# Spectral-norm order, a moved value projection, paired narrow steps and a split last tile in an attention and mixture-of-experts kernel

## The chip, the cores and the metric

The kernel runs on the 8 cores of one Trainium2 chip, one program on all of them. The metric is the device time in microseconds of the slowest core. No core talks to another: four cores share one batch entry, and core r of the four takes every fourth query row of it.

## The reference

```python
x = x + attention(layernorm(x))      # 16 heads of 16, causal; W_qkv and W_proj spectrally normed
x = x + moe(layernorm(x))            # 8 experts, top 2, and a shared one (two half experts here)
x = x + gate(layernorm(x))           # x * softplus(x W1) * sum(B * C)
x = x + moe(layernorm(x))

def sn_dense(x, W, u, sigma_param):
    v = W @ u;    v = v / norm(v)
    u2 = W.T @ v; u2 = u2 / norm(u2)
    sigma = einsum('c,cd,d->', v, W, u2)
    return x @ (sigma_param[0] / sigma * W)
```

x is 2 x 2048 x 256 in float32. A core has 512 query rows and up to 2048 keys. The scale of W_qkv enters the kernel only as a scale of the exponential's argument (squared, with 1/sqrt(16)) and as a factor on the values; the scale of W_proj enters only as a factor on W_proj, together with that of W_qkv.

## The kernel before

Each engine has its program written out by hand, with semaphores between them; nothing reorders the work.

**Start and prologue (0 to 73 us).** The rows are normed, transposed and projected to queries, keys and values, chunk by chunk of 512 keys. Each product of full precision is three products of split halves (`three`, L1054 to L1056). Softmax needs the maximum of each query row first: a list `STREAM` of items walks group by group (4 groups of 4 heads) over blocks of 128 queries by 512 keys. `max_item` (L1177) multiplies one block into one of three PSUM banks (`RING`), and VectorE takes its maximum (`take_max`: L1505 with a mask, L1508 without). An item waits until the maximum three items earlier is done. Items 20 to 27 are `pair` items: they multiply the difference of two key chunks (L1145 to L1147), ScalarE takes its positive part into `above` (L919), and VectorE adds it to a third product (L1494), so that one maximum serves two blocks. Items 28 to 31 are masked blocks of the last chunk. Item 32 opens group 1, and 41 items (`PROLOGUE`) lie ahead of the attention steps; between the last of them TensorE runs idle products (`fill`, L1273). After item 33 of the list comes a "turn": the maxima of group 0 are transposed and written by a DMA of ScalarE into the queries' last row (`transposed_max`, L935 and L937).

**The two spectral norms** are woven into these items. `back_piece` (L1121) multiplies a vector into the weights, `BACK_AT` puts four pieces after items 15 to 18 and four after items 28 to 31. ScalarE squares and sums the result (`sum_squares`, L865, L866), TensorE adds over the partitions (`norm_sums`, L1127, L1128, after the items in `SUM_AT`), ScalarE copies (L870), GpSimd takes powers and products (`scale`, L745 to L749), and VectorE makes `exp_scale` (L1472), for which the first exponential waits. W_qkv comes first before, W_proj second. Between `scale(0)` and `scale(1)` GpSimd has 14 short memsets (L754 to L761), and after `scale(1)` it makes `wph` (L768).

**The values of the last key chunk** are projected in two halves by `project_values`, twelve products each, ahead of items 20 and 24; ScalarE copies each half out (`values_out`, L839) among the pairs.

**Attention steps (73.5 to about 190 us).** 72 steps k: 16 per group for groups 0 to 2, then 24 shorter ones for the last. Step k computes `scores` for 128 keys (L1200, or L1197 once a step is narrow enough for both head pairs to share two banks: `joined`, from the ninth step of a group), ScalarE takes the exponential into one of three `pr` buffers (L964, L959), GpSimd masks it (L776), and `values` multiplies it with the values in plain float32 in four column tiles of 32 (L1221; L1224 for the last group), `LAG` = 2 steps behind. Each step also runs its share of maxima items of the next groups. In the last group two steps share one buffer, and `values_behind` issues two steps' values together on every second step.

**Experts (190 us to the end).** Four phases of ten experts over 256 tokens each: `up`, an elementwise part, `down` into a PSUM bank (two tiles of 128 tokens side by side), and `add_expert` on VectorE (L1683), which adds both tiles to x. `down(u)` runs two experts behind `up`; GpSimd makes the low halves it needs (L811). After the last `add_expert` SyncE stores 256 rows (L654).

Of the kernel before, what the change touches and what calls it, by code (L numbers as in the profile page):

```python
# [6 lines left out]
P = 128  # L7
B, N, D = 2, 2048, 256
# [4 lines left out]
KC = D // P  # L13
CH = 512
TPC = CH // P
QT = QN // P
KCH = N // CH
KT = N // P
EXP = 8
NE = 10  # L20
# [17 lines left out]
NG = H // HPG  # L38
# [39 lines left out]
NFIRST = FIRST + len(LATE)  # L78
# [11 lines left out]
AHEAD = 8  # L90
# [9 lines left out]

BACK = [(0, k, cols) for k in range(KC) for cols in ((0, CH), (CH, 3 * D))] + [(1, g, (0, D)) for g in range(NG)]
BACK_AT = dict(zip((15, 16, 17, 18, 28, 29, 30, 31), range(len(BACK))))
SUM_AT = {21: 0, 36: 1}
SCALE_AT = 30

# [66 lines left out]
def joined(k):  # L174
    return step_cols(k)[0] >= STEPS[k][3] - MINW
# [5 lines left out]
    return lo <= QB * j < hi  # L181


def prob_place(k):

    if k < LAST0:
        return k % PRING, 0
    t = k - LAST0
    return t // 2 % PRING, t % 2 * HALF - STEPS[k][2]


def prob_free(k):

    if k < LAST0:
        return k - PRING + 1
    t = k - LAST0
    return LAST0 - PRING + t // 2 + 1 if t < 2 * PRING else k - 2 * PRING + 1


def values_behind(k):  # L200

    if k < LAST0:
        return [k - LAG] if k >= LAG else []
    return [k - LAG - 1, k - LAG] if (k - LAST0) % 2 else []


def masks_through(k):
# [55 lines left out]
def build(nc, xk_in, xq_in, krow_in, live_in, wqkv_in, uqkv_in, sqkv_in, wproj_in, uproj_in, sproj_in,  # L263
# [11 lines left out]
    with ctx:  # L275
# [3 lines left out]
        def sem(name):  # L279
            return ctx.enter_context(nc.semaphore(name))  # L280
# [142 lines left out]
        for e in (7, 8, 0, 1):  # L423
# [62 lines left out]
        s_out = sem("s_out")  # L486
# [20 lines left out]
        def src_tiles(n):  # L507
            if n < NSEQ:
                t = x if SEQ[n] == "q" else xs[xs_of[n]]
                return [t[:, i, :] for i in range(TPC)]  # L510
            return [x[:, HT * half_of[n] + i, :] for i in range(HT)]

        @block.sync
        def _(sp):
# [134 lines left out]
            for e in range(7, NE):  # L649
                load_expert(e)  # L650

            for c in range(2):
                sp.wait_ge(s_acc, (2 + c) * NE + NE)
                sp.dma_start(out[c * HALF:(c + 1) * HALF, :].rearrange("(t p) d -> p t d", p=P),  # L654
                             x[:, c * HT:(c + 1) * HT, :]).then_inc(s_out, 16)
            sp.wait_ge(s_out, 32)

        @block.gpsimd
        def _(pool):
# [81 lines left out]

            def scale(i):

                pool.wait_ge(s_sg, i + 1)
                pool.tensor_tensor(pw[:, 2 * i:2 * i + 2], sg[:, 2 * i:2 * i + 2], pexp[:, :], ALU.pow).then_inc(s_pw, 1)  # L745
                pool.wait_ge(s_pw, 2 * i + 1)
                pool.tensor_tensor(rs[:, i:i + 1], pw[:, 2 * i:2 * i + 1], pw[:, 2 * i + 1:2 * i + 2], ALU.mult).then_inc(s_pw, 1)
                pool.wait_ge(s_pw, 2 * i + 2)
                pool.tensor_tensor(scl[:, i:i + 1], rs[:, i:i + 1], sp_in[:, i:i + 1], ALU.mult).then_inc(s_scl, 1)  # L749
# [64 lines left out]
        def _(act):  # L814
# [44 lines left out]
            def sum_squares(i):  # L859

                act.wait_ge(s_back, i + 1)
                if i == 0:
                    act.wait_ge(s_vr, 1)
                parts_ = slice(0, KC) if i == 0 else slice(KC, KC + NG)
                act.activation(vsq[:, parts_], vr[:, parts_], ACT.Square, accum_out=vs[:, i:i + 1])  # L865
                act.activation(sig_row[i], sig_row[i], ACT.Square, accum_out=us[:, i:i + 1]).then_inc(s_us, 1)  # L866

            def sums_copy(i):
                act.wait_ge(s_sum, i + 1)
                act.activation(sg[:, 2 * i:2 * i + 2], sig_ps[:, 2 * i:2 * i + 2], ACT.Copy).then_inc(s_sg, 1)  # L870

            def projection_high(n):
                act.wait_ge(s_w[n], 16)
# [177 lines left out]
        def _(pe):  # L1051
# [73 lines left out]
            def norm_sums(i):  # L1125
                pe.wait_ge(s_us, i + 1)
                pe.matmul(sig_ps[:, 2 * i:2 * i + 1], ones[:, :], vs[:, i:i + 1], start=True, stop=True)  # L1127
                pe.matmul(sig_ps[:, 2 * i + 1:2 * i + 2], ones[0:1, :], us[:, i:i + 1], start=True, stop=True).then_inc(s_sum, 1)  # L1128

            def pair(i, psum):  # L1130
                h, s, low, high = PAIRS[i]
# [75 lines left out]
            def values(k):  # L1207
                g, j, lo, end = STEPS[k]
                w0, _ = step_cols(k)
                i, shift = prob_place(k)  # L1210
                if masked(k):
                    pe.wait_ge(s_msk, masks_through(k))
                else:
                    pe.wait_ge(s_ex2, 2 * k + 2)
                if j == 0 and g > 0 and k != LAST0:
                    pe.wait_ge(s_oc, g)
                for h in range(HPG):
                    lhs = vt[:, j, VW * (HPG * g + h):VW * (HPG * g + h) + 32]
                    rows = slice(32 * h, 32 * h + 32)
                    if g < NG - 1:  # L1220
                        mm = pe.matmul(po[rows, w0:CH], lhs, pr[i][:, h, w0:CH], start=(j == 0), stop=(j == KT - 1))  # L1221
# [149 lines left out]
            def down(u):  # L1371
                ph, e = divmod(u, NE)
                pe.wait_ge(s_hlo, u + 1)
                if u >= 2:
                    pe.wait_ge(s_acc, u - 1)
                if e == EXP:
                    pe.wait_ge(s_gts, ph + 1)
                    pe.wait_ge(s_b2l, 1)
                for t in range(HT):
                    ts = slice(t * P, (t + 1) * P)  # L1380
                    o = py[u % 2][:, t * D:(t + 1) * D]
                    if e == EXP:
                        pe.matmul(o, gate_t[ph % 2][0:BROWS, ts], b2[0:BROWS, :], start=True, stop=False)
                    for kk in range(KC):
                        mm = three(o, hh[u % HRING][0][:, kk, ts], hh[u % HRING][1][:, kk, ts], whi[e][:, 2, kk, :], wlo[e][:, 2, kk, :],
                                   kk == 0 and e != EXP, kk == KC - 1)
                mm.then_inc(s_y, 1)


# [42 lines left out]
        def _(dve):  # L1432
# [35 lines left out]


            def exp_scale_of():  # L1470
                dve.wait_ge(s_scl, 1)
# [202 lines left out]

            def add_expert(u):
                ph, e = divmod(u, NE)
                dve.wait_ge(s_y, u + 1)
                dve.wait_ge(s_gate, ph + 1)
                if u > 0:
                    dve.wait_ge(s_acc, u)  # L1680
                for t in range(HT):
                    xs_ = x[:, HT * (ph % 2) + t, :]
                    i = dve.scalar_tensor_tensor(xs_, py[u % 2][:, t * D:(t + 1) * D], gate[ph % 2][:, t, e:e + 1], xs_, ALU.mult, ALU.add)  # L1683
                i.then_inc(s_acc, 1)

            def gate_inputs(c):
# [181 lines left out]
```

## Time and profile before

| | before |
|---|---|
| median of 3 runs | 389.78 us (388.85 to 391.01) |
| the profiled execution, its own time | 388.56 us |
| its span, slowest core | 386.8 us (cores: 385.6 to 386.8) |
| PE busy in the span | 372.3 us, 96% |
| DVE busy | 271.3 us, 70% |
| ACT busy | 221.6 us, 57% |
| POOL busy | 163.5 us, 42% |
| granted TensorE clock, mean of each core | 0.996 to 1.000 |

PE is TensorE, PEld its weight loads, DVE VectorE, ACT ScalarE, POOL GpSimd, SP SyncE. Busy time is not critical time: the chain of work that ended last follows each piece back to what released it. In the chain a product's piece is the time until the next could start; in the timeline the same product has its modelled duration, which overlaps the next.

### The profile page before, as it was taken

The numbers are of one execution on the slowest core, as the hardware profiler recorded it, in microseconds if no ns is written. First come the engines' busy times: TensorE is split into PE (matmuls) and PEld (weight loads), VectorE is DVE, ScalarE is ACT, GpSimd is POOL, SyncE is SP. The second block draws the span as 40 slices with busy tenths as digits, with TensorE's granted clock in tenths as the row PEclk, the third lists the DMA queues.
The fourth block names the chain that finished last, engine by engine and source line by source line (L and its number), as shares of the span: only waits on it lengthen the run. The fifth ranks groups of instructions, "written<-read, shape, count | busy, mean of one in ns | idle before, by whom it ended". The sixth has DMA issues, their size and how long they took to land.

```text
span 386.8 us, 7587 instructions; the slowest of 8 cores (385.6 to 386.8 us)
## 1 busy us (share of the span) xinstructions
PE 372.3 (96%) x2816; PEld 299.9 (78%) x2818; DVE 271.3 (70%) x643; ACT 221.6 (57%) x397; POOL 163.5 (42%) x242
## 2 busy tenths in 40 slices
PE   6898999999999999998999999999999999999996
PEld 6677655555555565465598999999999999999996
DVE  5885756988898898654358786668947688475443
ACT  1685554477677778778856744456345464443331
POOL 4659932434324624640358690140442314322231
PEclk9999999999999999999999999999999999999999
DMA  7859688299220002040083000000000000000000
GB/s 183 252 197 256 189 168 150 72 225 244 59 80 19 3 7 77 3 164 2 3 200 143 2 2 1 2 0 2 3 1 2 2 0 2 3 27 2 0 3 27
DMA packets 12416, 26.80 MB, mean 69 GB/s; under 512 B 3181, under 2 KB 5080, under 8 KB 11992
## 3 DMA queue, kind: packets, MB, share of 16 engines
q1 hardware_dynamic: 11494, 25.71, 25.0%
q10 hardware_dynamic: 886, 0.61, 0.7%
q8 instruction: 22, 0.36, 0.4%
q14 instruction: 14, 0.11, 0.1%
HBM read 20.09 MB, written 5.78 MB: 67 GB/s over the span
## 4 chain that ended last, share of the span: by engine, by line
PE 80%; DVE 9%; ACT 5%; issue 2%; DMA 2%; POOL 1%; ACTq 0%; DVEq 0%; POOLq 0%
PE ps L1054 10%; PE ps L1055 10%; PE ps L1056 10%; PE bank L1177 8%; PE bank L1221 6%; PE bank L1054 6%; PE bank L1055 6%; PE bank L1056 5%; PE ps L1197 5%; DVE part L1508 4%; PE ps L1200 3%; PE bank L1224 2%; ACT pr L959 2%; DMA x<-xq_in 2%; PE ps L1121 1%
## 5 line engine op out<-in xcount | busy, mean ns | idle before, releaser
L1054 PE MATMUL ps<-xtf,whi 128*128 128x256 f32 x320 | 91.2, 285 | 1.0 <-DVE hf L1763 1.0
L1055 PE MATMUL ps<-xtf,whi 128*128 128x256 f32 x320 | 90.5, 283 | 0.0
L1056 PE MATMUL ps<-xtf,w_lo 128*128 128x256 f32 x320 | 90.5, 283 | 0.0
L811 POOL TENSOR_TENSOR hh<-hf,hh 128x512 fp32r<-128x512 f32 x30 | 39.4, 1313 | 103.8 <-ACT hh L1030 103.8
L1030 ACT ACTIVATE hh<-hf 128x512 fp32r<-128x512 f32 x40 | 25.3, 633 | 65.6 <-DVE hf L1763 65.5
L1054 PEld LDWEIGHTS ps<-xtf,whi 128*128 128x128 f32 x320 | 61.2, 191 | 1.8 <-POOL w_lo L689 1.0
L1177 PE MATMUL bank<-kp,qp 97*128 97x512 f32 x144 | 59.1, 435 | 2.4 <-DVE part L1508 1.1
L1055 PEld LDWEIGHTS ps<-xtf,whi 128*128 128x128 f32 x320 | 61.2, 191 | 0.0
L1056 PEld LDWEIGHTS ps<-xtf,w_lo 128*128 128x128 f32 x320 | 61.2, 191 | 0.0
L1763 DVE SCALAR_TENSOR_TENSOR hf<-ps,b,sil 128x256 f32<-128x256 f32 x80 | 35.0, 478 | 33.9 <-PE ps L1056 20.8
L1508 DVE TENSOR_REDUCE part<-bank 128x1 f32<-128x512 f32 x84 | 53.2, 684 | 6.6 <-PE bank L1177 6.2
L964 ACT ACTIVATE pr<-ps,exp_scale 128x1024 f32<-128x1024 f32 (+7 forms) x48 | 41.8, 924 | 14.1 <-PE ps L1200 14.1
L689 POOL TENSOR_TENSOR w_lo<-w_raw,whi 128x256 fp32r<-128x256 f32 x60 | 45.5, 781 | 5.4 <-ACT whi L832 5.2
L776 POOL TENSOR_SCALAR_AFFINE_SELECT pr<-pr 128x128 f32<-128x128 f32 x64 | 20.9, 329 | 59.4 <-ACT pr L964 37.1
L1054 PE MATMUL bank<-whi,hh 128*128 128x256 f32 x160 | 45.9, 287 | 0.0
L959 ACT ACTIVATE pr<-ps,exp_scale 128x1024 f32<-128x1024 f32 (+7 forms) x48 | 37.2, 800 | 14.5 <-PE ps L1197 14.4
L1177 PEld LDWEIGHTS bank<-kp,qp 97*128 97x128 f32 x144 | 26.3, 189 | 24.7 <-DVE part L1508 13.5
L1055 PE MATMUL bank<-w_lo,hh 128*128 128x256 f32 x160 | 45.3, 283 | 0.0
L1056 PE MATMUL bank<-whi,hh 128*128 128x256 f32 x160 | 45.2, 283 | 0.0
L1683 DVE SCALAR_TENSOR_TENSOR x<-bank,gate,x 128x256 f32<-128x256 f32 x80 | 34.8, 476 | 14.7 <-PE bank L1056 14.7
L1505 DVE CUSTOM_DVE_ANT_0 bank<-bank,mask_max 128x512 f32<-128x512 f32 x60 | 40.4, 712 | 5.0 <-PE bank L1177 4.7
L1020 ACT ACTIVATE sil<-ps,b 128x256 f32<-128x256 f32 x80 | 33.3, 467 | 17.3 <-PE ps L1056 17.1
(234 smaller groups left out, 715.3 us busy)
## 6 DMA issues: line engine op xcount, KB each, us to landing
w_raw<-wffn_in SPq DMA_DIRECT2D x10, 768.0 KB, 7.6
k_split<-kst SPq DMA_DIRECT2D x8, 512.0 KB, 4.9
kp<-k_split SPq DMA_DIRECT2D x6, 512.0 KB, 15.0
xs<-xk_in SPq DMA_DIRECT2D x3, 512.0 KB, 11.3
qp<-q_split SPq DMA_DIRECT2D x24, 64.0 KB, 4.5
kp<-k_split SPq DMA_DIRECT2D x12, 128.0 KB, 5.2
kp<-k_split SPq DMA_DIRECT2D x3, 384.0 KB, 9.6
q_split<-kst SPq DMA_DIRECT2D x2, 512.0 KB, 3.7
```

The costliest lines, as they stand in the source:

```text
L689: pool.tensor_tensor(piece_of(wlo, wd_lo, piece), piece_of(wraw, wd_raw, piece), piece_of(whi, wd_hi, piece).bitcast(f32), ALU.subtract).t ...
L811: pool.tensor_tensor(hh[u % HRING][1][:, :, :], hf[u % 2][:, :, :], hh[u % HRING][0][:, :, :].bitcast(f32), ALU.subtract).then_inc(s_hlo, 1)
L959: act.activation(pr[i][:, :, w0 + shift:end + shift], both[:, :, w0 - end + MINW:MINW], ACT.Exp, scale=exp_scale[:, 0:1]).then_inc(s_ex2, 2)
L964: act.activation(pr[i][:, 2 * r:2 * r + 2, w0:CH], ps2[r][:, :, w0:CH], ACT.Exp, scale=exp_scale[:, 0:1]).then_inc(s_ex2, 1)
L1054: pe.matmul(out_ap, lh, rh, start=start, stop=False)
L1055: pe.matmul(out_ap, lh, rl, start=False, stop=False)
L1056: return pe.matmul(out_ap, ll, rh, start=False, stop=stop)
L1177: pe.matmul(psum[:, :], qp[g % RING][0:MROW, query_place(h), s * P:(s + 1) * P], kp[0:MROW, (HPG * g + h) // 2, c * CH:(c + 1) * CH], star ...
L1505: dve.tensor_tensor_reduce(out=ring[i % RING][:, :], in0=ring[i % RING][:, :], in1=mask_max[:, :], scale=1.0, scalar=-3e38, op0=ALU.add, o ...
L1508: dve.tensor_reduce(part[g % 2][:, h, s, c:c + 1], ring[i % RING][:, :], AX.X, ALU.max).then_inc(s_mx, 1)
L1683: i = dve.scalar_tensor_tensor(xs_, py[u % 2][:, t * D:(t + 1) * D], gate[ph % 2][:, t, e:e + 1], xs_, ALU.mult, ALU.add)
L1763: i = dve.scalar_tensor_tensor(hf[u % 2][:, k, :], ps2[u % 2][:, 1, k * HALF:(k + 1) * HALF], b13[:, 1, KC * e + k:KC * e + k + 1], sil[u ...
```

## The change

1. **The norms change places.** `BACK` lists the four pieces of W_proj first and the four of W_qkv second, at the same items; `NORMS = (1, 0)` maps the first and second pass of `sum_squares`, `norm_sums`, `sums_copy` and `scale` onto W_proj and W_qkv. The second `norm_sums` goes from item 36 to item 34, right behind the turn. The first W_qkv piece waits until the first sums are copied out, since both use one PSUM tile. GpSimd's 14 memsets wait for the last piece. `exp_scale` is made behind the maximum of item 40 in place of item 30.
2. **Half a value projection moves** from ahead of item 24 to ahead of item 32; ScalarE copies it out behind the second `sum_squares`.
3. **Group 0's narrow steps go in twos.** Steps 8 to 15 share `pr` buffers pairwise, and their `values` are issued two at a time on odd steps, as in the last group.
4. **The last tiles apart.** The last `down` puts its second tile into the other PSUM bank, which it may touch only when expert 38's add is done; the first tile's add starts as soon as that tile is complete, and the last 256 rows are stored by two DMAs of 128 rows each.

```diff
-BACK = [(0, k, cols) for k in range(KC) for cols in ((0, CH), (CH, 3 * D))] + [(1, g, (0, D)) for g in range(NG)]
+BACK = [(1, g, (0, D)) for g in range(NG)] + [(0, k, cols) for k in range(KC) for cols in ((0, CH), (CH, 3 * D))]
+NORMS = (1, 0)
-SUM_AT = {21: 0, 36: 1}
-SCALE_AT = 30
+SUM_AT = {21: 0, NFIRST + 2: 1}
+SCALE_AT = NFIRST + AHEAD
...
+def halved(k):
+    return k >= LAST0 or (joined(k) and STEPS[k][0] == 0)
...
 def values_behind(k):
-    if k < LAST0:
-        return [k - LAG] if k >= LAG else []
-    return [k - LAG - 1, k - LAG] if (k - LAST0) % 2 else []
+    if k >= NSTEP or halved(k):
+        return [k - LAG - 1, k - LAG] if k % 2 else []
+    return [k - LAG] if k >= LAG else []
...
+        def down_ps(u, t):
+            return py[(u + (t if u == NU - 1 else 0)) % 2][:, t * D:(t + 1) * D]
...
             scale(0)
+            pool.wait_ge(s_back, 2)
             pool.memset(rden[:, :], 1.0).then_inc(s_pconst, 1)
...
-                if i in (2, 5):
-                    values_out(KCH - 1, i // 3)
+                if i == 2:
+                    values_out(KCH - 1, 0)
...
             sum_squares(1)
+            values_out(KCH - 1, 1)
             transposed_max(STREAM.index((0, "turn")))
             sums_copy(1)
...
+                if i == NG:
+                    pe.wait_ge(s_sg, 1)
...
-            last_values = {taken: 0, taken + 4: 1}
+            last_values = {taken: 0, NFIRST: 1}
...
+                    o = down_ps(u, t)
+                    if u == NU - 1 and t == 1:
+                        pe.wait_ge(s_acc, u)
...
+                    if u == NU - 1:
+                        dve.wait_ge(s_y if t else s_y0, NU if t else 1)
...
+            sp.wait_ge(s_acc, NU - NE)
+            sp.dma_start(out[0:HALF, :].rearrange("(t p) d -> p t d", p=P), x[:, 0:HT, :]).then_inc(s_out, 16)
+            for t in range(HT, QT):
+                if t == HT:
+                    sp.wait_ge(s_acc0, 1)
+                else:
+                    sp.wait_ge(s_acc, NU)
+                sp.dma_start(out[t * P:(t + 1) * P, :], x[:, t, :]).then_inc(s_out, 16)
```

## Rows read from the trace of the kernel before

**Rows 1.** The page, part 4: shares of the chain that ended last, by engine.

```profile
PE 80%; DVE 9%; ACT 5%; issue 2%; DMA 2%; POOL 1%; ACTq 0%; DVEq 0%; POOLq 0%
```

**Rows 2.** Busy time of each engine in group 0's steps 8 to 15 (x: instructions).

```profile
92.70:104.10 11.40, 11.40 (x100) 6.13 (x96) 9.13 (x24) 7.40 (x14) 5.40 (x12) 1.00 0.50 101
```

**Rows 3.** The chain that ended last, 44 to 80 us: start, us, what.

```profile
52.07 0.95 PE ps L1121 x2
...
53.45 0.52 PE ps L1121 x2
...
54.40 0.12 PE ps L1054
...
60.24 0.36 PE ps L1054
...
68.16 0.52 PE ps L1121 x2
...
71.36 0.31 PE ps L1128 x2
...
72.26 5.51 DVE part L1508 x9
...
78.97 0.41 PE ps L1200 x2
```

**Rows 4.** Timeline, 54 to 80 us, ACT, POOL and DVE: start, us, instruction.

```profile
54.22 0.78 ACT L866 ACTIVATE ps<-ps 1x768 f32<-1x768 f32 x1
...
59.49 0.61 ACT L839 ACTIVATE vt<-ps 128x512 f32<-128x512 f32 x1
...
61.28 0.53 POOL L754 MEMSET rden<- 128x512 f32 x1
...
68.04 0.21 DVE L1472 TENSOR_SCALAR exp_scale<-scl 128x1 f32<-128x1 f32 x1
...
69.28 0.70 DVE L1505 CUSTOM_DVE_ANT_0 bank<-bank,mask_max 128x512 f32<-128x512 f32 x1
...
71.95 0.70 POOL L745 TENSOR_TENSOR pw<-sg,pexp 128x2 f32<-128x2 f32 x1 [8.94 <-ACT sg L870]
...
74.41 4.02 ACT L964 ACTIVATE pr<-ps,exp_scale 128x1024 f32<-128x1024 f32 x4 [2.54 <-PE ps L1200]
```

**Rows 5.** The chain that ended last, 88 to 112 us, same columns as rows 3.

```profile
95.89 0.62 PE bank L1221 x8
96.51 0.43 PE bank L1177
...
97.13 0.23 PE bank L1177
...
97.78 0.57 PE bank L1221 x8
...
99.07 0.52 PE bank L1221 x8
...
105.78 3.17 DVE part L1508 x5
```

**Rows 6.** The chain that ended last, 168 to 184 us: a pair of last-group steps.

```profile
170.19 0.95 PE bank L1224 x16
```

**Rows 7.** Timeline, 374 to 387 us: the last two adds, a product, the store.

```profile
381.74 0.88 DVE L1683 SCALAR_TENSOR_TENSOR x<-bank,gate,x 128x256 f32<-128x256 f32 x2 [0.82 <-PE bank L1056]
...
382.40 0.28 PE L1054 MATMUL bank<-whi,hh 128*128 128x256 f32 x1
...
383.31 0.88 DVE L1683 SCALAR_TENSOR_TENSOR x<-bank,gate,x 128x256 f32<-128x256 f32 x2 [0.70 <-PE bank L1056]
384.22 0.39 SPq L654 DMA_DIRECT2D x_out<-x  x1
```

**Rows 8.** DMA issues: count, KB each, median us from issue to landing.

```profile
x_out<-x SPq DMA_DIRECT2D x2, 256.0 KB, 2.2
...
qp<-mneg_t ACTq DMA_DIRECT2D x4, 8.0 KB, 2.0
```

More of the change, by code:

```diff
@@ L181, in masked, with prob_turn @@
     return lo <= QB * j < hi
+def halved(k):
+    return k >= LAST0 or (joined(k) and STEPS[k][0] == 0)
+def prob_turn(k):
+    return sum(not halved(i) or i % 2 == 0 for i in range(k + 1)) - 1
 def prob_place(k):
-    if k < LAST0:
-        return k % PRING, 0
-    t = k - LAST0
-    return t // 2 % PRING, t % 2 * HALF - STEPS[k][2]
+    _, j, _, hi = STEPS[k]
+    return prob_turn(k) % PRING, j % 2 * HALF - (hi - HALF) if halved(k) else 0
 def prob_free(k):
[L194 to L197, printed above, removed]
+    j = STEPS[k][1]
+    return max(i + 1 for i in range(k) if prob_place(i)[0] == prob_place(k)[0] and prob_turn(i) < prob_turn(k)
+               and (not halved(i) or not halved(k) or (STEPS[i][1] - j) % 2 == 0))
 def values_behind(k):
-    if k < LAST0:
-        return [k - LAG] if k >= LAG else []
-    return [k - LAG - 1, k - LAG] if (k - LAST0) % 2 else []
+    if k >= NSTEP or halved(k):
+        return [k - LAG - 1, k - LAG] if k % 2 else []
+    return [k - LAG] if k >= LAG else []
 def masks_through(k):
@@ L485, in build @@
             sem(n) for n in ("s_dp", "s_dz", "s_dbc", "s_dab", "s_de", "s_dl", "s_dr", "s_dx"))
-        s_out = sem("s_out")
+        s_out, s_y0, s_acc0 = sem("s_out"), sem("s_y0"), sem("s_acc0")
         s_b2z, s_b2, s_b2h, s_b2l, s_gth = (sem(n) for n in ("s_b2z", "s_b2", "s_b2h", "s_b2l", "s_gth"))
@@ L650, in _ @@
                 load_expert(e)
[L652 to L656, printed above, removed]
+            sp.wait_ge(s_acc, NU - NE)
[6 more added lines that the diff above has]
+                sp.dma_start(out[t * P:(t + 1) * P, :], x[:, t, :]).then_inc(s_out, 16)
+            sp.wait_ge(s_out, 3 * 16)
         @block.gpsimd
@@ L742, in scale @@
             def scale(i):
+                w = NORMS[i]
                 pool.wait_ge(s_sg, i + 1)
-                pool.tensor_tensor(pw[:, 2 * i:2 * i + 2], sg[:, 2 * i:2 * i + 2], pexp[:, :], ALU.pow).then_inc(s_pw, 1)
+                pool.tensor_tensor(pw[:, 2 * w:2 * w + 2], sg[:, 2 * w:2 * w + 2], pexp[:, :], ALU.pow).then_inc(s_pw, 1)
                 pool.wait_ge(s_pw, 2 * i + 1)
-                pool.tensor_tensor(rs[:, i:i + 1], pw[:, 2 * i:2 * i + 1], pw[:, 2 * i + 1:2 * i + 2], ALU.mult).then_inc(s_pw, 1)
+                pool.tensor_tensor(rs[:, w:w + 1], pw[:, 2 * w:2 * w + 1], pw[:, 2 * w + 1:2 * w + 2], ALU.mult).then_inc(s_pw, 1)
                 pool.wait_ge(s_pw, 2 * i + 2)
-                pool.tensor_tensor(scl[:, i:i + 1], rs[:, i:i + 1], sp_in[:, i:i + 1], ALU.mult).then_inc(s_scl, 1)
+                pool.tensor_tensor(scl[:, w:w + 1], rs[:, w:w + 1], sp_in[:, w:w + 1], ALU.mult).then_inc(s_scl, 1)
             pool.wait_ge(s_sigma, 2 * 16)
@@ L863, in sum_squares @@
                     act.wait_ge(s_vr, 1)
-                parts_ = slice(0, KC) if i == 0 else slice(KC, KC + NG)
-                act.activation(vsq[:, parts_], vr[:, parts_], ACT.Square, accum_out=vs[:, i:i + 1])
-                act.activation(sig_row[i], sig_row[i], ACT.Square, accum_out=us[:, i:i + 1]).then_inc(s_us, 1)
+                w = NORMS[i]
+                parts_ = slice(0, KC) if w == 0 else slice(KC, KC + NG)
+                act.activation(vsq[:, parts_], vr[:, parts_], ACT.Square, accum_out=vs[:, w:w + 1])
+                act.activation(sig_row[w], sig_row[w], ACT.Square, accum_out=us[:, w:w + 1]).then_inc(s_us, 1)
             def sums_copy(i):
                 act.wait_ge(s_sum, i + 1)
-                act.activation(sg[:, 2 * i:2 * i + 2], sig_ps[:, 2 * i:2 * i + 2], ACT.Copy).then_inc(s_sg, 1)
+                w = NORMS[i]
+                act.activation(sg[:, 2 * w:2 * w + 2], sig_ps[:, 2 * w:2 * w + 2], ACT.Copy).then_inc(s_sg, 1)
             def projection_high(n):
@@ L1125, in norm_sums @@
             def norm_sums(i):
+                w = NORMS[i]
                 pe.wait_ge(s_us, i + 1)
-                pe.matmul(sig_ps[:, 2 * i:2 * i + 1], ones[:, :], vs[:, i:i + 1], start=True, stop=True)
-                pe.matmul(sig_ps[:, 2 * i + 1:2 * i + 2], ones[0:1, :], us[:, i:i + 1], start=True, stop=True).then_inc(s_sum, 1)
+                pe.matmul(sig_ps[:, 2 * w:2 * w + 1], ones[:, :], vs[:, w:w + 1], start=True, stop=True)
+                pe.matmul(sig_ps[:, 2 * w + 1:2 * w + 2], ones[0:1, :], us[:, w:w + 1], start=True, stop=True).then_inc(s_sum, 1)
             def pair(i, psum):
@@ L1220, in values @@
                     if g < NG - 1:
-                        mm = pe.matmul(po[rows, w0:CH], lhs, pr[i][:, h, w0:CH], start=(j == 0), stop=(j == KT - 1))
+                        mm = pe.matmul(po[rows, w0:CH], lhs, pr[i][:, h, w0 + shift:CH + shift], start=(j == 0), stop=(j == KT - 1))
                     else:
@@ L1380, in down @@
                     ts = slice(t * P, (t + 1) * P)
-                    o = py[u % 2][:, t * D:(t + 1) * D]
+                    o = down_ps(u, t)
+                    if u == NU - 1 and t == 1:
+                        pe.wait_ge(s_acc, u)
                     if e == EXP:
@@ L1386, in down @@
                                    kk == 0 and e != EXP, kk == KC - 1)
+                    if u == NU - 1 and t == 0:
+                        mm.then_inc(s_y0, 1)
                 mm.then_inc(s_y, 1)
@@ L1470, in exp_scale_of @@
             def exp_scale_of():
-                dve.wait_ge(s_scl, 1)
+                dve.wait_ge(s_scl, NORMS.index(0) + 1)
                 dve.tensor_scalar(exp_scale[:, :], scl[:, 0:1], scl[:, 0:1], HD ** -0.5, ALU.mult, ALU.mult).then_inc(s_scale, 1)
@@ L1676, in add_expert @@
                 ph, e = divmod(u, NE)
-                dve.wait_ge(s_y, u + 1)
+                if u < NU - 1:
+                    dve.wait_ge(s_y, u + 1)
                 dve.wait_ge(s_gate, ph + 1)
@@ L1682, in add_expert @@
                     xs_ = x[:, HT * (ph % 2) + t, :]
-                    i = dve.scalar_tensor_tensor(xs_, py[u % 2][:, t * D:(t + 1) * D], gate[ph % 2][:, t, e:e + 1], xs_, ALU.mult, ALU.add)
+                    if u == NU - 1:
+                        dve.wait_ge(s_y if t else s_y0, NU if t else 1)
+                    i = dve.scalar_tensor_tensor(xs_, down_ps(u, t), gate[ph % 2][:, t, e:e + 1], xs_, ALU.mult, ALU.add)
+                    if u == NU - 1 and t == 0:
+                        i.then_inc(s_acc0, 1)
                 i.then_inc(s_acc, 1)
```

## The prediction, made before the changed kernel was run

> **What bounds the kernel now.** I read the page's chain first: 80% of it is TensorE, 9% VectorE, 5% ScalarE [rows 1]. So an edit is worth what it takes off TensorE's own line, or off the short stretches where another engine is late. Then I read the three places that the change touches, each in its own view. (a) The prologue, in the chain from 44 to 80 us: TensorE follows itself up to 72.26 us, and then nine plain maxima of VectorE are the chain for 5.51 us [rows 3]. There the reader sees that moving TensorE's work ahead of 72.26 pays only if VectorE starts those maxima earlier. (b) Group 0's narrow steps, in the busy time by stretch: TensorE is busy in 11.40 of 11.40 us, VectorE in 9.13, ScalarE in 7.40 [rows 2]. TensorE alone bounds them. (c) The tail, in the timeline: last product, two adds, store [rows 7].
>
> **Part 1, the norms, and part 2, the moved half projection; these go together.** A W_qkv pass is two wide pieces of 0.95 us and two of 0.52, 2.94 us in all; a W_proj pass is four of 0.52, 2.08 us [rows 3]. The swap takes 0.86 us out of the first pass, which ends about 53.1 instead of 53.97, and puts it into the second. TensorE's total is unchanged. The half projection, twelve products at 0.12 or 1.44 us [rows 3], moves from 60.24 to behind the second pass. At 60.24 TensorE had stood idle for about 0.3 us and its first product took 0.36 instead of 0.12, because the copy of the first half out of PSUM, 0.61 us, had only begun at 59.49 [rows 3, 4]. That wait of about 0.5 us goes, and with it the 1.44 us. Pairs 4 to 7 then run at 59.1 to 62.0. They now follow each other at the pace of their copies and of VectorE (0.6 to 0.7 us each), so I leave 0.3 us of new waits there. Item 28 starts near 62.1 instead of 64.9. Four items (0.43 each after a piece) and the W_qkv pieces, 4.6 us together, put the last piece's end at 66.7, before at 68.16 + 0.52 = 68.68 [rows 3]. Then come a fill and the half projection: item 32 starts near 68.4 and not 68.7.
>
> VectorE's first masked maximum of group 1, at 69.28 before [rows 4], thus starts at about 68.95, after an idle stretch. But the second sums now stand ahead of the third of these items, not after the fourth. The norm products (0.12 and 0.31 us [rows 3]) and a fill delay it to 70.8. Two masked maxima at 0.70 [rows 4] end at 72.2, where the nine plain ones begin: before, 72.26. The gain of the earlier prologue is almost all used up: the norm sums stood before the fifth item and now stand before the third, and cost VectorE a gap in either place. Best case, with no such gap, is 0.7 us earlier; worst, TensorE loses its lead in the pairs, and it is 0.5 us later.
>
> **The first exponential.** `exp_scale` took 0.21 us at 68.04 and nobody waited; the first exponential started at 74.41, released by its scores [rows 4]. Now it is made behind item 40's maximum: 72.2 plus four maxima at 0.61 (5.51/9 [rows 3]) plus 0.21 gives 74.85, 0.45 us later. What waits for it is ScalarE alone, and on it step 2's scores. The first four exponentials take 4.02 us [rows 4], so the second pair ends at 78.87 and step 2's second scores may start then; in the chain they started at 78.97 [rows 3]. The delay is just covered. If the cover fails, each tenth counts in full. The path of the scale itself has room: last piece 66.7, Square over 768 columns 0.78 with its accumulator read about 1.2 [rows 4], sums at 69.9, a copy behind the turn's copy and DMA issue near 70.8, power and two products about 1.3 us from there (the power is 0.70 [rows 4]): scale at 72.2, 2.4 us ahead of its use. The 14 memsets of GpSimd (the first 0.53, all about 1.7 us [rows 4]) move to 66.7 to 68.5, ahead of the second scale but done before its sums come: no cost. They stood in an idle stretch of VectorE before and stand in one again. The new wait for the first sums' copy ahead of the first W_qkv piece is met 3 us early. I take 0 for parts 1 and 2, from 0.7 us of gain to 0.5 of loss.
>
> **Part 3, group 0's twos.** Between values and the float32-rounded products TensorE loses time. The item behind values takes 0.43, one behind another product 0.23 [rows 5]: 0.20 us on leaving. Values of 256 and 224 columns cost 0.57 and 0.52 alone [rows 5], 1.09 together; the last group's joined pair of the same widths takes 0.95 [rows 6]: 0.14 us on entering. A removed burst saves 0.34 us. Steps 8 to 15 had eight bursts and have four, so 1.36 us. What could eat it: on an even step TensorE runs scores and items only, about 1 us, and comes to the next scores sooner. They wait for the exponential two steps back, started before the long burst, so it is done; ScalarE's 4.0 us of idle time in the stretch and VectorE's 2.3 [rows 2] exceed 1.36. The pr buffers come free no later, except that step 10 needs values 6, which are now issued in step 9 and so before it. Step 16 needs group 1's maxima row, whose DMA takes 2.0 us [rows 8] and has some 0.2 us of room left; that and the ring of three may cost a tenth. Behind step 16 VectorE is the chain again for 3.17 us [rows 5], but its maxima are fed by TensorE, had gaps before it, and shift with it. I take 1.3 us, from 0 to 1.4.
>
> The Trainium skill, page "TensorEngine Tiling (Array Packing)", section "Key Properties", says that a change of the tiling mode drains TensorE. The values here are in 32-column tiles and the scores are not, so by that rule what is paid per change is saved per removed change; the trace agrees, at 0.20 us on leaving.
>
> **Part 4, the last tiles.** The last down's second tile ran from 382.40 [rows 7]. Now the second tile goes into the bank that expert 38's add still reads. That add runs 381.74 to 382.62 [rows 7], so the second tile starts near 382.68, 0.28 us late, and with its unhidden weight load ends about 383.65 instead of just before 383.31. The first tile's add (0.44, half of 0.88 [rows 7]) is then done beside it. The last add starts at 383.7 and takes 0.48: 384.18, before 384.19. What is won is lost by the wait. Left is the smaller store. The nearest rows are 2.2 us for 256 KB and 2.0 for 8 KB [rows 8]; 128 KB lies nearer the first: 0.1 us. Bounds: 0.5 + 0.2 if the wait cost nothing, and a loss of 0.1 if the two stores hinder each other. I take 0.1.
>
> The Trainium skill, page "DMA: Bandwidth & Descriptors", section "Anatomy of one DMA", gives a fixed 2.0 us and a term of bytes over 436 GB/s for GpSimd's path. By it halving 256 KB would save an estimated 0.3 us, not 0.1, and the sum would be 0.2 us lower.
>
> **The sum.** 0 + 1.3 + 0.1 = 1.4 us of gain. Against the profiled execution's own 388.56 us (span 386.8 and 1.8 around it) this is 387.2. That execution lies 1.2 us below the median of the three runs, 389.78. I put the gain against the median: 388.4 us, 0.36% less. A measurement of this kernel can tell 0.5%, about 1.95 us, from no change; the forecast is inside that.
>
> **The rivals.**
> - All of it pays: the prologue by 0.7 (VectorE fed without a gap, the scale in time), the twos by 1.4, the tail by 0.5 to 0.7. For it: TensorE stood idle in the prologue at 60.2, and the same order of values already works in the last group. Against: the wait on expert 38's add in the tail, and exp_scale behind item 40. Sum 2.7: 387.1. Chance 0.23.
> - The twos do not do what they say: burst and pause alternate, scores or maxima wait on even steps, and TensorE's saved 1.36 us turn into waits for ScalarE or the ring. For it: three ring banks only, and VectorE at 9.13 of 11.40 us [rows 2]. Against: both have more idle time than is saved. Sum 0.1: 389.7. Chance 0.17.
> - Slower: the scale arrives late. It is made last in the prologue, through ScalarE (behind value copy, turn and DMA issue), GpSimd and VectorE in turn. Up to a first exponential at 74.8 it is covered; beyond, each microsecond counts. If the chain waits in order at each engine and ends at 78.3, 3.5 us late, less the 1.3 of the twos: 392.0. Against: 2.4 us of room by the count above. Chance 0.06.
>
> **How the numbers follow.** The forecast, with a gain of 0.7 to 1.9 us, has 0.54, the rivals 0.23, 0.17 and 0.06. Faster by over 0.5%: the first rival and 0.02 of the forecast's edge, 0.25. Slower by over 0.5%: the last, 0.06. Within: 0.69. The range goes from 387.0 (the first rival's middle, with its lower half left out) to 390.0 (the second with 0.3 us of loss in the prologue). Left out are 0.12 below and 0.08 above.
>
> **What would show it.** Right: in the chain the nine plain maxima start within 0.3 us of 72.26; the first exponential starts at 74.7 to 75.0 and is released by exp_scale; step 16's scores come 1.1 to 1.4 us sooner behind step 2's than before; bursts in steps 8 to 15 are x16, four of them; the last add ends as long after the last GpSimd split as before, with a gap of about 0.3 us between the last down's tiles. Wrong: idle time on TensorE in steps 8 to 15; a start of the plain maxima well before 72; a first exponential after 75.2; the last two tiles without a gap.

## The result and the profile after

| | before | changed |
|---|---|---|
| median | 389.27 us (18 runs) | 388.10 us (18 runs) |
| ratio of the two | 1 | 0.9966, 95% interval 0.9951 to 0.9980 |
| profiled execution, its own time | 388.56 us | 387.33 us |
| span, slowest core (all cores) | 386.8 us (385.6 to 386.8) | 385.6 us (384.7 to 385.6) |

The change makes the kernel 0.34% faster, between 0.8 and 1.9 us. The forecast was 1.4 us or 0.36%, and 388.4 us. Single runs far above the rest, up to 427 us with the cores of one half of the chip at a lower clock, occur with both kernels; they are left out of the ratios but not out of the medians.

The total came out nearly as forecast. Its terms did not, so the document goes by stretches. Up to step 16, and from the last low half to the last add, the eight cores agree to about 0.05 us, while they differ by a microsecond in when the first norm piece starts. So I read the start of named instructions in each core's timeline, subtract, and take the median of the eight cores. The marks are: the first norm piece (at 48.5 to 49.7 us), the first exponential, the scores of steps 8, 16 and 32, the last low half on GpSimd, the end of the last add, and the end of the span.

| stretch, us, median of 8 cores | before | changed | difference | forecast |
|---|---|---|---|---|
| first norm piece to first exponential | 24.74 | 25.17 | +0.43 | +0.45 |
| first norm piece to step 8 | 43.39 | 43.64 | +0.25 | 0 |
| step 8 to step 16 | 11.00 | 10.30 | -0.70 | -1.3 |
| step 16 to step 32 | 31.38 | 31.35 | -0.03 | 0 |
| last low half (GpSimd, start) to end of last add | 3.96 | 3.93 | -0.03 | 0 |
| end of last add to end of span | 2.62 | 2.17 | -0.45 | -0.1 |
| first norm piece to end of span | 337.13 | 336.21 | -0.92 | -1.4 |

The change loses 0.25 us in the prologue, wins 0.70 in the narrow steps and 0.45 in the last store. The shortest of the eight spans says the same without any marks: 384.6 to 384.9 us in every run of the changed kernel, 385.5 to 385.7 in every run of the kernel before that was made beside no_twos, below.

**Prologue.** The chain that ended last in the changed kernel, from its page's slowest core (start, us, what):

```profile
62.63 0.95 PE ps L1146 x2
...
66.46 0.52 PE ps L1146 x2
...
69.89 0.31 PE ps L1154 x2
...
70.52 0.25 PE bank L1203
...
70.80 0.70 DVE bank L1536
...
72.20 2.34 DVE part L1539 x4
74.54 0.13 DVE exp_scale L1503
...
74.69 2.13 ACT pr L986 x2
...
76.87 0.71 PE ps L1226 x2
```

These lines answer to rows 3. The last W_qkv piece ends at 66.98 (L1146; forecast 66.7). VectorE gets the item behind the norm sums at 70.80 and its plain maxima begin at 72.20: both as forecast, to 0.05 us by the page's times and to 0.15 counted from the first norm piece, which starts at 49.5 on this core and at 49.7 on the one that the forecast was read from. `exp_scale` is on the chain, and so is ScalarE's first step (L986), which was not there before. Step 1's second scores (L1226) wait for it until 76.87, and the items behind them come late too. VectorE's timeline shows it. Before:

```profile
72.26 7.29 DVE L1508 TENSOR_REDUCE part<-bank 128x1 f32<-128x512 f32 x12 [0.23 <-PE bank L1177]
```

Changed:

```profile
74.58 3.07 DVE L1539 TENSOR_REDUCE part<-bank 128x1 f32<-128x512 f32 x5
77.85 0.69 DVE L1539 TENSOR_REDUCE part<-bank 128x1 f32<-128x512 f32 x1 [0.20 <-PE bank L1203]
```

Before, twelve plain maxima follow each other without a gap; changed, VectorE stands idle for 0.20 us ahead of the tenth.

**Narrow steps.** The same view, steps 12 to 16:

```profile
98.31 0.95 PE bank L1247 x16
99.25 0.32 PE ps L1223
...
99.92 0.04 ACT pr L981
99.96 0.55 issue
100.50 0.26 ACT mneg_t L956
...
100.78 0.52 ACTq L958
...
101.42 0.59 ACT pr L981
...
102.06 0.39 PE ps L1223
```

Bursts are x16 as meant. Against rows 5, where TensorE follows TensorE through this stretch, ScalarE is in the chain here: the turn's copy (L956) and its DMA issue of 0.52 us (L958) stand ahead of step 13's exponential, and the scores of step 15 wait for that until 102.06. Before the change, ScalarE had issued the same DMA and then still waited for step 13's scores (its timeline):

```profile
101.12 0.52 ACTq L937 DMA_DIRECT2D qp<-mneg_t  x1
101.76 0.58 ACT L959 ACTIVATE pr<-ps,exp_scale 128x384 f32<-128x384 f32 x1 [0.67 <-PE ps L1197]
```

**Tail.** Timeline, chain and DMA issues of the changed kernel:

```profile
381.57 0.28 PE L1078 MATMUL bank<-whi,hh 128*128 128x256 f32 x1
381.96 0.39 PE L1076 MATMUL bank<-whi,hh 128*128 128x256 f32 x1
...
382.97 0.48 DVE L1717 SCALAR_TENSOR_TENSOR x<-bank,gate,x 128x256 f32<-128x256 f32 x1 [0.50 <-PE bank L1078]
```

```profile
381.03 0.89 DVE x L1717 x2
381.91 0.04 issue
381.96 0.39 PE bank L1076
```

```profile
x_out<-x SPq DMA_DIRECT2D x1, 256.0 KB, 2.2
x_out<-x SPq DMA_DIRECT2D x2, 128.0 KB, 1.8
```

These answer to rows 7 and 8. Between the last down's two tiles TensorE starts nothing from 381.57 to 381.96, where the products otherwise follow each other at 0.12 us: the wait for expert 38's add, 0.27 us; the chain passes from that add to the product. The two stores of 128 rows land in 1.8 us each.

### The profile page after: what moved, and what is told of

It is laid out like the page before. It is cut to its first block, busy times and chain, and to the rows that moved or that the text cites. A ratio compares the mean times of both kernels' runs of the same rounds, so it can differ in the third digit from the quotient of the medians.

```text
span 385.6 us, 7590 instructions; the slowest of 8 cores (384.7 to 385.6 us)
## 1 busy us (share of the span) xinstructions
PE 371.8 (96%) x2818; PEld 300.5 (78%) x2818; DVE 271.5 (70%) x643; ACT 221.9 (58%) x397; POOL 163.8 (42%) x242
## 4 chain that ended last, share of the span: by engine, by line
PE 80%; DVE 9%; ACT 6%; issue 2%; DMA 2%; POOL 1%; ACTq 0%; DVEq 0%; POOLq 0%
PE ps L1076 10%; PE ps L1077 10%; PE ps L1078 10%; PE bank L1203 8%; PE bank L1247 6%; PE bank L1076 6%; PE bank L1077 5%; PE bank L1078 5%; PE ps L1223 4%; DVE part L1539 4%; PE ps L1226 3%; PE bank L1250 2%; ACT pr L981 2%; DMA x<-xq_in 2%; PE ps L1146 1%
## 5 line engine op out<-in xcount | busy, mean ns | idle before, releaser
L986 ACT ACTIVATE pr<-ps,exp_scale 128x1024 f32<-128x1024 f32 (+7 forms) x48 | 41.8, 924 | 14.8 <-PE ps L1226 10.8
L795 POOL TENSOR_SCALAR_AFFINE_SELECT pr<-pr 128x128 f32<-128x128 f32 x64 | 21.0, 330 | 59.0 <-ACT pr L986 37.6
```

What stands on the lines that cost most here:

```text
L986: act.activation(pr[i][:, 2 * r:2 * r + 2, w0:CH], ps2[r][:, :, w0:CH], ACT.Exp, scale=exp_scale[:, 0:1]).then_inc(s_ex2, 1)
```

## The experiments

All are edits of the changed kernel. A verdict on a few tenths of a microsecond cannot come from the whole time, whose interval is 0.15 to 0.4% wide to either side, so each is read in the stretches above. In one set of runs the mean granted clock of the cores was 0.983 to 0.994 instead of 1.0 (turn_later, late_stores, tail6, all_twos), which made the experts' part 0.8 us longer in each (187.9 instead of 187.1 us from the last group's last `values` product to the last low half); stretches that leave this part out are comparable, but for all_twos, where the clock fell in the attention steps too.

| kernel | first norm piece to first exp. | to step 8 | step 8 to 16 | low half to last add's end | last add to end | median us | ratio to before (95%) |
|---|---|---|---|---|---|---|---|
| before | 24.74 | 43.39 | 11.00 | 3.96 | 2.62 | | 1 |
| changed | 25.17 | 43.64 | 10.30 | 3.93 | 2.17 | 388.10 | 0.9966 (0.9951 to 0.9980) |
| no_twos | 25.17 | 43.62 | 11.00 | 3.93 | 2.16 | 390.08 | 1.0009 (0.9974 to 1.0045) |
| norms_back | 24.74 | 43.37 | 10.30 | 3.94 | 2.17 | 388.35 | 0.9968 (0.9941 to 0.9995) |
| one_store | 25.17 | 43.62 | 10.30 | 3.94 | 2.65 | 389.23 | 0.9991 (0.9971 to 1.0012) |
| scale37 | 24.58 | 43.41 | 10.30 | 3.94 | 2.16 | 388.77 | 0.9973 (0.9939 to 1.0007) |
| turn_later | 25.17 | 43.64 | 9.89 | 3.93 | 2.14 | 388.69 | 0.9965 (0.9951 to 0.9979) |
| late_stores | 25.17 | 43.67 | 10.31 | 3.93 | 2.72 | 389.66 | 0.9989 (0.9962 to 1.0015) |
| tail6 | 25.17 | 43.67 | 10.30 | 3.57 | 2.18 | 388.22 | 0.9967 (0.9939 to 0.9996) |
| all_twos | 25.17 | 43.67 | 10.29 | 3.93 | 2.17 | 390.89 | 1.0033 (1.0016 to 1.0049) |
| sums36 | 25.09 | 43.56 | 10.30 | 3.93 | 2.18 | 388.83 | 0.9975 (0.9942 to 1.0008) |
| best_old_norms | 24.74 | 43.36 | 9.90 | 3.57 | 2.16 | 387.82 | 0.9948 (0.9912 to 0.9984) |
| best_all | 24.57 | 43.39 | 9.89 | 3.56 | 2.17 | 387.11 | 0.9904 (0.9868 to 0.9941) |

### Each part undone

**no_twos**

```diff
-    return k >= LAST0 or (joined(k) and STEPS[k][0] == 0)
+    return k >= LAST0
```

> The changed kernel with group 0's values issued step by step again. Counted on each core from the first norm piece (about 49.5 us), the changed kernel's step 16 came 0.45 us sooner than before although its step 8 came 0.27 us later, so I put 0.72 us down to the twos. Theory A (the twos give 0.72 here and nothing is given back later): step 16 comes 0.7 us later than in the changed kernel, and the time is 0.7 us above it. Rival B (the 0.72 is what the later start left of a larger gain, as steps 8 to 15 caught up by themselves): step 16 moves by 0.2 us or less.

Step 8 to 16 takes 11.00 us again, exactly as before the change; theory A holds and B falls. The steps did not catch up by themselves.

**norms_back**

```diff
-BACK = [(1, g, (0, D)) for g in range(NG)] + [(0, k, cols) for k in range(KC) for cols in ((0, CH), (CH, 3 * D))]
-NORMS = (1, 0)
+BACK = [(0, k, cols) for k in range(KC) for cols in ((0, CH), (CH, 3 * D))] + [(1, g, (0, D)) for g in range(NG)]
+NORMS = (0, 1)
...
-SUM_AT = {21: 0, NFIRST + 2: 1}
-SCALE_AT = NFIRST + AHEAD
+SUM_AT = {21: 0, 36: 1}
+SCALE_AT = 30
...
-            pool.wait_ge(s_back, 2)
...
-            last_values = {taken: 0, NFIRST: 1}
+            last_values = {taken: 0, taken + 4: 1}
```

> The changed kernel with the norms, the half value projection and exp_scale where they were before; the twos and the split tail stay. Theory A (the late exp_scale costs more than the removed idle time gives): the first exponential comes 0.42 us sooner after the first norm piece, step 8 about 0.27 us sooner, and the time is 0.3 us under that of the changed kernel. Rival B (the new order helps once the twos are there, since TensorE is ahead by 0.15 us when the steps begin): time 0.1 to 0.5 us above the changed kernel.

The first exponential comes 0.43 us sooner and step 8 0.27 us sooner. Parts 1 and 2 together cost 0.25 to 0.27 us, with the twos or without them. In the whole time this is too little to be seen. The two parts were only undone together, so what each does alone is not shown.

**one_store**

```diff
-            for t in range(HT, QT):
-                if t == HT:
-                    sp.wait_ge(s_acc0, 1)
-                else:
-                    sp.wait_ge(s_acc, NU)
-                sp.dma_start(out[t * P:(t + 1) * P, :], x[:, t, :]).then_inc(s_out, 16)
-            sp.wait_ge(s_out, 3 * 16)
+            sp.wait_ge(s_acc0, 1)
+            sp.wait_ge(s_acc, NU)
+            sp.dma_start(out[HALF:QN, :].rearrange("(t p) d -> p t d", p=P), x[:, HT:QT, :]).then_inc(s_out, 16)
+            sp.wait_ge(s_out, 2 * 16)
```

> The changed kernel with its last 256 rows stored by one DMA behind the last add, the adds and banks as changed. In the changed kernel the span ended 2.15 us behind the last add, before 2.6 us. Theory A (the size of the last DMA is what counts): 2.55 to 2.6 us again, time 0.4 us above the changed kernel. Rival B (the gain is in the adds, the store is as short either way): span end 2.15 us behind the last add, time unchanged.

From the last add to the end it takes 2.65 us: theory A. The adds apart are worth nothing without the store apart. Whether it is the size or the early first store, the next one tells.

**late_stores**

```diff
                 if t == HT:
                     sp.wait_ge(s_acc0, 1)
-                else:
                     sp.wait_ge(s_acc, NU)
```

> The changed kernel with both stores of 128 rows issued only behind the last add, one after the other on SyncE (0.39 us each to issue). Theory A (the time from the last issue to landing depends on that DMA's own size): the span ends 2.15 us behind the second issue's start, so 0.4 us or more later than in the changed kernel. Rival B (what counts is the total data in flight at the end): the same span end as with one DMA of 256 rows, 2.6 us behind the last add.

2.72 us. Both theories gave nearly this total, so the verdict rests on the issues. SyncE's timeline and the landing of the stores in this run:

```profile
385.53 0.82 SPq L670 DMA_DIRECT2D x_out<-x  x2
```

Two issues take 0.82 us, one 0.40, so the second one starts about 0.42 us late, and the stores land in 1.8 us as in the changed kernel (its DMA lines above). 2.72 less 0.42 is 2.30, within 0.15 of the 2.17 of the changed kernel and 0.35 under one_store: the last DMA's own size sets most of it. The first store must be issued before the last add is done; else its issue eats what the size gives.

### The suspected waits, one by one

**scale37**

```diff
-SCALE_AT = NFIRST + AHEAD
+SCALE_AT = NFIRST + 5
```

> The changed kernel with exp_scale behind the maximum of item 37 in place of item 40. The scale was ready on GpSimd at 72.23 us, exp_scale was made at 74.46. Theory A (VectorE's queue alone holds the first exponential back): it comes 0.4 to 0.6 us sooner, now released by its scores, step 8 comes 0.2 to 0.3 us sooner, and the time is 0.25 us lower. Rival B (VectorE is the bound of the first steps anyway): the first exponential is sooner, step 8 is not, and the time is unchanged.

Theory A. The first exponential comes 0.59 us sooner and step 8 0.23 us sooner. ScalarE's and VectorE's timelines of this run (a core whose first norm piece starts 1.9 us later than in the chain above):

```profile
76.03 2.13 ACT L986 ACTIVATE pr<-ps,exp_scale 128x1024 f32<-128x1024 f32 x2 [3.20 <-PE ps L1226]
```

```profile
74.60 0.21 DVE L1503 TENSOR_SCALAR exp_scale<-scl 128x1 f32<-128x1 f32 x1
```

The exponential is released by its scores again (PE L1226), 1.2 us behind `exp_scale`. The place of one 0.2 us instruction in VectorE's queue was the whole cost of parts 1 and 2.

**sums36**

```diff
-SUM_AT = {21: 0, NFIRST + 2: 1}
+SUM_AT = {21: 0, NFIRST + 4: 1}
```

> The changed kernel with the second norm sums behind item 36, where they stood before, instead of item 34; exp_scale stays behind item 40. In the changed kernel VectorE stood idle for 0.39 us ahead of the maximum of item 35 and its plain maxima began 22.5 us after the first norm piece, as before. Theory A (the sums cost VectorE the same gap wherever they stand): the gap moves to item 37, the plain maxima and the first exponential move by less than 0.15 us. Rival B (ahead of item 35 the gap is larger, since VectorE had no lead yet): the first exponential comes 0.3 us or more sooner.

Theory A: the first exponential moves by 0.08 us. VectorE's gap, 0.39 us ahead of item 35 in the changed kernel, stands ahead of item 37 here and is 0.22 us. So the sums do cost VectorE a gap in either place, a slightly smaller one in the later.

**turn_later**

```diff
                 act.activation(mneg_t[:, :], ring[i % RING][0:HPG * QT, 0:P], ACT.Copy).then_inc(s_mts, 1)
+                if g == 1:
+                    return
+                maxima_out(g)
+
+            def maxima_out(g):
                 act.wait_ge(s_mts, g + 1)
                 act.dma_start(qp[g % RING][MROW:ROWS, :, :]...
...
+                if k and (1, "turn") in [STREAM[i] for i in SLOTS[k - 1]]:
+                    maxima_out(1)
```

> The changed kernel with ScalarE's DMA issue of group 1's maxima moved behind the exponential of step 13. In the changed kernel TensorE stood idle ahead of step 15's scores for that exponential, which began 0.67 us late behind the turn's copy and a DMA issue of 0.52 us. Theory A (the issue on ScalarE is what the twos ran into): no wait ahead of step 15's scores, step 16 comes 0.2 to 0.3 us sooner unless the maxima row now lands too late for it. Rival B (the row's landing, 2.0 us, has no room): TensorE waits ahead of step 16 for the DMA instead and the time stays the same or rises by 0.1 to 0.3 us.

Theory A, with more than it expected: step 8 to 16 takes 9.89 us, 0.41 less. The chain of this run, steps 12 to 16 (start, us, what):

```profile
99.86 0.95 PE bank L1254 x16
100.81 0.32 PE ps L1230
101.12 0.11 PE bank L1194
...
101.71 0.24 PE bank L1210
101.95 0.12 PE ps L1230
102.07 0.73 PE bank L1254 x16
102.80 0.32 PE ps L1230
...
104.17 0.52 PE bank L1254 x16
104.69 0.43 PE ps L1233
```

Every piece is TensorE; the maxima row landed in time. The twos are worth 11.00 - 9.89 = 1.11 us now, of the 1.36 that four removed bursts save.

**tail6**

```diff
-            return py[(u + (t if u == NU - 1 else 0)) % 2][:, t * D:(t + 1) * D]
+            return (misc if u == NU - 1 and t == 1 else py[u % 2])[:, t * D:(t + 1) * D]
...
-                    if u == NU - 1 and t == 1:
-                        pe.wait_ge(s_acc, u)
```

> The changed kernel with the second tile of the last down in a third PSUM bank, free by then, and so without the wait on expert 38's add. Theory A (that wait cost what the split of the adds won): no gap between the two tiles, the last add starts 0.35 us sooner after the last GpSimd split, and the time is 0.35 us lower. Rival B (VectorE is busy with the first tile's add until 382.48 us and holds the last one): the gain is 0.3 us at most, or less than 0.1 if products into the new bank are slower.

The last add ends 0.36 us sooner. VectorE's timeline and the end of the chain:

```profile
382.64 2.07 DVE L1714 SCALAR_TENSOR_TENSOR x<-bank,gate,x 128x256 f32<-128x256 f32 x4 [0.82 <-PE bank L1078]
```

```profile
384.07 0.13 PE bank L1078
384.20 0.02 issue
384.23 0.48 DVE x L1714
```

The wait is gone, and theory A holds. TensorE's last product, not the first tile's add, releases the last add: the four adds take 2.07 us where four times 0.48 is 1.92, so VectorE still stands idle for about 0.15 us among them, and rival B falls.

**all_twos**

```diff
-    return k >= LAST0 or (joined(k) and STEPS[k][0] == 0)
+    return k >= LAST0 or joined(k)
```

> The changed kernel with the narrow steps of groups 1 and 2 in twos as well. Theory A (each removed burst is worth 0.34 us wherever TensorE bounds, less what ScalarE's queue takes back): 0.4 to 0.8 us lower per group, 0.8 to 1.4 us in all. Rival B (ScalarE has the output's copies beside its exponentials in groups 1 and 2 and TensorE waits for it there): no gain, or a loss up to 1 us.

No gain, as rival B has it, and slower than before the change by 0.33%. From step 16's scores to the last group's last `values` product the changed kernel takes 89.0 to 89.1 us on each core. Here four cores (1, 3, 4 and 6) take 89.0 to 89.2, and the other four 90.6 to 91.8. The chain in group 2's narrow steps, in a stretch where the granted clock is 1.00:

```profile
158.63 0.91 ACT pr L981
...
159.61 0.31 POOL pr L795
159.92 1.65 POOL rdb L804
161.56 0.27 POOL pr L795
```

In groups 1 and 2 the other engines carry the previous group's output beside the steps: here the values wait for ScalarE's exponential and then for GpSimd, whose mask (L795) stands behind a product of 1.65 us (L804). On core 1 TensorE is busy 0.7 us less than in the changed kernel in each of the stretches 104 to 135 and 135 to 166 us (29.88 for 30.54, 29.15 for 29.85), and from step 16 to step 48 it takes 62.3 us against 62.4: at full clock the waits take back what the removed bursts save, and no more.

The loss lies on the other four cores, and there the granted clock fell. Core 0, in windows of 4 us (window, length, busy time of PE, PEld, DVE, ACT and POOL with their instructions, granted clock, DMA share, GB/s):

```profile
158.00:162.00 4.00, 3.36 (x41) 1.66 (x39) 2.28 (x7) 2.42 (x4) 3.36 (x6) 1.00 0.01 2
162.00:166.00 4.00, 3.02 (x26) 2.38 (x24) 0.00 (x0) 1.83 (x4) 2.28 (x5) 0.63 0.28 72
166.00:170.00 4.00, 4.00 (x32) 3.05 (x28) 0.00 (x0) 1.66 (x2) 0.31 (x1) 0.52 0.93 309
```

Core 4, without the fall:

```profile
162.00:166.00 4.00, 3.03 (x37) 2.21 (x35) 0.00 (x0) 1.83 (x4) 2.86 (x6) 1.00 0.01 2
```

Over the ten runs of this kernel 54 of 80 cores show a mean granted clock under 0.99, against 44 of 240 for the kernel before on the same chip. So the slowdown goes with the clock. TensorE had the same idle time ahead of it on both cores, so what makes the clock fall on one and not on the other is not shown.

### Together

**best_all** is scale37, turn_later and tail6 in one kernel; **best_old_norms** is norms_back, turn_later and tail6.

> The changed kernel with three edits together: exp_scale behind item 37, group 1's maxima DMA issued behind the exponential of step 13, and the last tile in a third bank without the wait. Singly they moved their own stretch by 0.23, 0.41 and 0.36 us on every core. Theory A (they lie one behind the other on the path and add up): 1.0 us less from the first norm piece to the end than in the changed kernel, 1.9 to 2.0 less than before. Rival B (an earlier start of step 8 or 16 brings back a wait that one of them had room for): 0.6 us or less under the changed kernel.

> The same as best_all, but with the norms, the half value projection and exp_scale as before the change in place of exp_scale behind item 37. Theory A (the new order of the norms is worth nothing by itself): within 0.05 us of best_all from the first norm piece to step 8, and the same time. Rival B (the new order leaves the steps a lead that pays once the other waits are gone): best_all is 0.15 us or more ahead.

The three edits add up: from the first norm piece to the end best_all takes 335.10 us, 1.1 less than the changed kernel and 2.0 less than before. Measured, its ratio to before is 0.9904 (0.9868 to 0.9941), which is clear of the kernel before, and 387.11 us is the lowest median measured. Its traces bear out 0.5% of that 1%; the lower end of the gain in the interval, 0.6%, is near it. best_old_norms takes 335.12 us in the same stretch and reaches step 8 at 43.36 instead of 43.39. The shortest of the eight spans is 383.5 to 383.7 us in every run of both. So the new order of the norms is worth nothing by itself, even with its own delay taken out; the intervals of the whole times overlap and do not tell the two kernels apart.

## Why the prediction was right, and where it was not

**Parts 1 and 2 (taken as 0; measured +0.25 us).** The working for TensorE and VectorE held within 0.3 us: last piece 66.7 against 66.98 (the 0.3 us of new waits among the pairs was named in the working and left out of its 62.1), item 35 at 70.8 against 70.80, plain maxima at 72.2 against 72.20, first exponential at 74.85 against 74.69, 0.45 us late against 0.43. The scale was ready at 72.23 and the memsets cost nothing. The step that failed is "The delay is just covered". I looked at step 2's scores only; step 1's second scores already wait for the first exponential's second half (until 76.87), the three items behind them go out late, and VectorE, which had no gap there before, stands idle for 0.20 us. Of 0.43 us, 0.25 to 0.27 came through. norms_back and scale37 show it from both sides. The prediction had said what it would cost if the cover failed, "each tenth counts in full"; it was six tenths of it.

**Part 3 (1.3 us; measured 0.70).** Counted as the prediction's own sign has it, from step 2's first scores to step 16's, it is 0.53 us sooner and not 1.1 to 1.4, since part of the prologue's loss falls behind step 2; and idle time on TensorE in steps 8 to 15, its sign of being wrong, is there. The price of a burst, 0.34 us, stood: without ScalarE's wait 1.11 of 1.36 us arrive. What failed is the sentence that on even steps the scores' exponential "is done; ScalarE's 4.0 us of idle time in the stretch" exceed what is saved. Idle time summed over a stretch says nothing about the one place where two things on an in-order queue collide. The turn's copy and DMA issue had stood in a gap of ScalarE before the change (step 13's exponential was released by its scores, 0.12 us after the issue had ended); with the even step shortened the gap was gone and 0.41 us was paid there. I had named the turn's DMA, but only its landing, not the time its issue takes on ScalarE's queue. The remaining 0.25 us fits the two places in the chain of turn_later, in steps 9 and 11, where an item takes 0.30 and 0.38 us instead of 0.23; no run took those away.

**Part 4, the adds (0; measured -0.03).** Right by its steps: the wait on expert 38's add gave back what the split won (forecast 0.28 us late, measured 0.27), and tail6 took it out for 0.36.

**Part 4, the store (0.1 us; measured 0.45).** The term was mis-sized. I took it between 256 KB at 2.2 us and 8 KB at 2.0 us. The latter row was a transfer into on-chip memory issued by ScalarE, not a store to memory, and was no lower bound for this one: 128 KB landed in 1.8, and the row itself reads 1.8 in the changed kernel. The rule cited from the Trainium skill, "DMA: Bandwidth & Descriptors", section "Anatomy of one DMA", gave an estimated 0.3 us for halving the bytes; the measured 0.4 us of landing is nearer to that than to my row. The fixed 2.0 us that the Trainium skill gives there, for GpSimd's path, was not seen on SyncE's: the whole landing took 1.8.

**The sum.** 0.25 us too optimistic in the prologue and 0.6 in the steps, 0.35 too pessimistic at the store: 0.92 us by the traces where 1.4 stood, and 0.8 to 1.9 by the times. That the total came out as forecast was in part luck: the terms' misses made up for each other, the traces bear out two thirds of it, and the three runs from which it was counted had a median 0.5 us above that of all 18.

**The rivals.** That all of it pays fell at three places, each now with its number: 0.25 us from the late scale, 0.41 from the DMA issue, 0.36 from the bank wait. With those removed (best_all) three quarters of its 2.7 us are there, 2.0. That the twos do nothing fell with no_twos. The late scale, the rival on the slow side, had the right mechanism at a small size, and it counts from earlier than 74.8, from which the prediction let it count. sums36 brought the first exponential 0.08 us sooner and step 8 as much; taking that as its slope, the late scale costs from about 0.17 us of delay on, or 74.6, which is an estimate from these rows.

## What to carry to other kernels

- Before counting a stretch's idle time on another engine as cover, walk its queue in order through the shortened steps and give each DMA issue its time (0.52 us here): removed slack shows at one collision, not in the sum.
- A small instruction that many wait for must be placed by when its input is ready (72.2 us), not at a convenient end of a list (74.5 us).
- A split last tile pays through its last store: issue the first part early, so that only half the bytes are left behind the last result, and give the second tile a bank that nobody is still reading.
- A saved burst is worth its time only where TensorE is the bound. In groups 1 and 2 the same edit won nothing on cores at full clock (89.0 to 89.2 us against 89.0 to 89.1) and lost where the granted clock fell.

## What was not expected of the hardware

- A store of 128 KB landed 0.4 us sooner than one of 256 KB (1.8 against 2.2 us), and the span ended 0.45 us sooner behind the last add.
- With TensorE's narrow bursts of group 2 paired (all_twos), the granted clock of core 0 fell to 0.63 and 0.52 of full speed in 162 to 170 us, which is for the most part the lower of its two levels, 1.2 GHz in place of 2.4. TensorE had been busy for 3.36 of the 4 us before. Core 4, with the same 3.36 us, kept 1.00.
- Stretches between named instructions up to step 16, and from the last low half to the last add, repeated within 0.05 us over cores and over runs, at a spread of whole times of a microsecond and more. Effects of 0.1 us, 0.03% of the kernel, can be read there. Later stretches are less even: step 32 to step 48 took 30.9 to 31.3 us over the cores of the changed and the former kernel, and the end behind the last add 2.15 to 2.35 in the changed one.
